# The attention loop: two half-width exponentials per step, and no gate on the step behind

## Chip, cores and metric

The kernel runs on eight cores of one Trainium2 chip, each core on one sequence of the batch, with no traffic between them. The metric is the device time of the slowest core in microseconds (us).

## What is computed

One layer: x + attention(layernorm(x)), then x + FFN(layernorm(x)). A core has 2048 tokens of 1024 features. Attention has 16 heads of 64, is causal, and adds a power-law decay to the scores:

```python
scores = jnp.einsum('bhnd,bhmd->bhnm', Q, K) / jnp.sqrt(jnp.float32(dk))
scores = scores + power_law_mask(N, DECAY_SCALE)[None, None]
attn = jax.nn.softmax(scores, axis=-1)
out = jnp.einsum('bhnm,bhmd->bhnd', attn, V)
out = out.transpose(0, 2, 1, 3).reshape(B, N, D)
return out @ Wo + bo
```

The mask is `-0.25 * log(i - j)` below the diagonal and `-inf` above it. The FFN is a complex linear layer whose weight is built from two small factors.

## The kernel before

The program is written out by hand. `P.emit(engine, ..., waits, inc)` appends an instruction to one engine's queue, with the semaphore values it waits for. Each engine runs its queue in order, so the order of the calls in the source is the order of work. The semaphores tE, aE and vE count what TensorE (PE), ScalarE (ACT) and VectorE (DVE) have finished.

The stages are: layer norm and transposes (to about 156 us), Q and K of the first pair of heads and all of V (to about 256 us), attention over eight pairs of heads with the Q and K of the next pair computed between them (to about 1775 us), then output projection, second layer norm and FFN.

Attention of a pair has S = 40 steps, `steps = [(c, mt)]`: query chunks c of 512 tokens, and for each the key tiles mt of 128 tokens up to the diagonal (4, 8, 12 and 16 of them). A step has four parts:

- `emit_ST(k)` (L567, L573): PE makes the scores of both heads for one key tile, transposed, into `stP[k % 2]`, a PSUM tile of 128x1024 with one head in each half. It waits for the exponential of step k-2, which frees the buffer.
- `emit_exp(k)` (L590): ACT writes the exponential of all 1024 columns into one of four slots of `PTb`.
- `emit_mult(k, gate)` (L604, L609): two DVE multiplies of 512 columns put the decay on, in place, one head each.
- `emit_attnV(k, pgate)` (L632, L640, L647, L653): PE adds probabilities times V into `pv` for both heads, and the row sums (a matmul with ones) into `pr`. Behind the last key tile of a chunk, DVE takes the reciprocal of `pr` (L677) and multiplies `pv` by it (L680).

Two gates go beyond what the data needs. The multiplies of step k-1 wait for the exponential of step k, and attnV of step k-2 waits for the multiplies of step k-1:

```python
                for k in range(S):
                    emit_ST(k)
                    emit_exp(k)
                    if k >= 1:
                        emit_mult(k - 1, er[k])
                    if k >= 2:
                        emit_attnV(k - 2, pgate=mrr[k - 1])
```

At the end of a pair a drain on ACT and one on DVE stand in for the step that is missing (L694, L697). Then PE goes on to Q and K of the next pair (L370). `emit_wbuild_unit` gives GpSimd (POOL) four units of the FFN weight per pair (L507, L509), which run beside the Q and K work and the first steps of a pair.

Of the kernel before, what the change touches and what calls it, by code (L numbers as in the profile page):

```python
# [10 lines left out]
AF = mybir.ActivationFunctionType  # L11
# [52 lines left out]
PARANOID = False  # L64


def build_program():
# [29 lines left out]
    P = Plan()  # L97

    with ExitStack() as TOP:
# [17 lines left out]
        vE = Sem(TOP, nc, "vE")  # L117
        aE = Sem(TOP, nc, "aE")
# [54 lines left out]
        def mask_step(step):  # L173
# [19 lines left out]
            elif step == 3:  # L193
# [7 lines left out]
               waits=[(dBq, ds_bq)])  # L201
# [63 lines left out]
        with ExitStack() as PS1:  # L265
# [4 lines left out]
            for i in range(NT + 2):  # L270
                if i < NT:
# [5 lines left out]
                        waits=wslot, inc=dX[i % 3], k=16)  # L277
# [5 lines left out]
                if 2 <= i and i - 2 < NT:  # L283
# [10 lines left out]
                    for j in range(FT):  # L294
# [3 lines left out]
                            waits=(tw if j == 0 else []),  # L298
                            inc=(tE if j == FT - 1 else None))
# [10 lines left out]
        ae_decay = mask_state["ae_decay"]  # L310
# [10 lines left out]
        PTb = attnscope.enter_context(nc.sbuf_tensor("PTb", [128, 4 * 1024], BF16))  # L321
# [4 lines left out]
        negCS = attnscope.enter_context(nc.sbuf_tensor("negCS", [128, 2], F32))  # L326
# [5 lines left out]
        stP = [pscope.enter_context(nc.psum_tensor("stP0", [128, 1024], F32)),  # L332
               pscope.enter_context(nc.psum_tensor("stP1", [128, 1024], F32))]
# [106 lines left out]
        with ExitStack() as WVS:  # L440
            WvS = WVS.enter_context(nc.sbuf_tensor("WvS", [128, FT * 512], BF16))
            for half in range(2):
                lastmm_for_dma = None
                if half == 1:
# [4 lines left out]
                    waits=([lastmm_for_dma] if lastmm_for_dma else []), inc=dWv, k=16)  # L449
                dg_wv = dWv.v  # L450
                for mt in range(NT):
                    j, pw = pool.acquire()
                    for tin in range(FT):
                        w = []
                        if tin == 0:
# [6 lines left out]
                               waits=w, inc=(tE if tin == FT - 1 else None))  # L462
                    mmrec = tE.v
                    evw = [(tE, mmrec)]
                    if mt == 0 and half == 0:
# [5 lines left out]
                                waits=evw, inc=vE)  # L471
# [71 lines left out]
        with ExitStack() as AVS:  # L543
# [7 lines left out]
            for p in range(PAIRS):  # L551
                pi = p % 2
# [4 lines left out]
                S = len(steps)  # L557
                g0 = gstep
                strec = {}
                er = {}  # L560
                mrr = {}

                def emit_ST(k):
                    c, mt = steps[k]
                    j = k % 2
                    w = [(aE, ng)] + stp_wait[j]
                    P.emit("tensor", lambda t, j=j, pi=pi, mt=mt, c=c: t.matmul(  # L567
                        stP[j][:, 0:512],
                        KTs[0:64, pi * SEQ + mt * 128:pi * SEQ + (mt + 1) * 128],
                        QTs[0:64, pi * SEQ + c * 512:pi * SEQ + (c + 1) * 512],  # L570
                        start=True, stop=True, tile_position=(0, 0)),
                        waits=w)
                    P.emit("tensor", lambda t, j=j, pi=pi, mt=mt, c=c: t.matmul(  # L573
                        stP[j][:, 512:1024],
                        KTs[64:128, pi * SEQ + mt * 128:pi * SEQ + (mt + 1) * 128],
                        QTs[64:128, pi * SEQ + c * 512:pi * SEQ + (c + 1) * 512],
                        start=True, stop=True, tile_position=(64, 0)),
                        inc=(None if PARANOID else tE))
                    if PARANOID:
                        P.emit("tensor", lambda t: t.drain(fusable=False), inc=tE)  # L580
                    strec[k] = tE.v

                def emit_exp(k):
                    j = k % 2
                    slot = (g0 + k) % 4
                    we = [(tE, strec[k])]
                    if (g0 + k - 4) in gav:
                        we.append((tE, gav[g0 + k - 4]))
                    e_ = P.emit("scalar", lambda s, j=j, slot=slot, pi=pi:
                                s.activation(PTb[:, slot * 1024:(slot + 1) * 1024],  # L590
                                             stP[j][:, 0:1024], AF.Exp,
                                             bias=negCS[:, pi:pi + 1]),
                                waits=we, inc=aE)
                    if PARANOID:
                        e_ = P.emit("scalar", lambda s: s.drain(fusable=False), inc=aE)
                    er[k] = e_
                    stp_wait[j] = [(aE, e_)]
                    exp_by_j[j] = e_

                def emit_mult(k, gate):  # L600
                    c, mt = steps[k]
                    slot = (g0 + k) % 4
                    off = 384 + c * 512 - mt * 128
                    P.emit("vector", lambda v, slot=slot, off=off: v.tensor_mul(  # L604
                        PTb[:, slot * 1024:slot * 1024 + 512],
                        PTb[:, slot * 1024:slot * 1024 + 512],
                        decayS[:, off:off + 512]),
                        waits=[(aE, gate), (aE, ae_decay)])
                    m_ = P.emit("vector", lambda v, slot=slot, off=off: v.tensor_mul(  # L609
                        PTb[:, slot * 1024 + 512:(slot + 1) * 1024],  # L610
                        PTb[:, slot * 1024 + 512:(slot + 1) * 1024],
                        decayS[:, off:off + 512]),
                        inc=vE)
                    mrr[k] = m_

                def emit_attnV(k, pgate=None):
# [70 lines left out]
                for k in range(S):  # L687
                    emit_ST(k)
                    emit_exp(k)
                    if k >= 1:  # L690
                        emit_mult(k - 1, er[k])
                    if k >= 2:
                        emit_attnV(k - 2, pgate=mrr[k - 1])
                dr = P.emit("scalar", lambda s: s.drain(fusable=False), inc=aE)  # L694
                emit_mult(S - 1, dr)
                emit_attnV(S - 2, pgate=mrr[S - 1])
                pdr = P.emit("vector", lambda v: v.drain(fusable=False), inc=vE)  # L697
                emit_attnV(S - 1, pgate=pdr)
                gstep = g0 + S
                pool.free_req[0] = (aE, exp_by_j[0]) if exp_by_j[0] else None  # L700
                pool.free_req[1] = (aE, exp_by_j[1]) if exp_by_j[1] else None
# [3 lines left out]
                if p + 1 < PAIRS:  # L705
                    negc[p + 1] = emit_qk_compute(p + 1)
                    if DEBUG_TAPS and p + 1 == PAIRS - 1:
                        P.emit("gpsimd", lambda g: g.dma_start(
                            out=taps["t_qt"], in_=QTs[:, :]),
                            waits=[(aE, negc[p + 1])], inc=dG, k=16)  # L710
# [4 lines left out]
                for _ in range(4):  # L715
# [3 lines left out]
                   waits=[(vE, aev_last)], inc=vE)  # L719
# [10 lines left out]
            waits=[(tE, attn_done_t)], inc=dWo, k=16)  # L730
# [4 lines left out]
        with nc.sbuf_tensor("bfS", [1, D], F32) as bfS:  # L735
            P.emit("sync", lambda s: s.dma_start(out=bfS[:, :], in_=dbf),
                   waits=[(tE, attn_done_t)], inc=dBf, k=16)
            ds_bf = dBf.v
            P.emit("vector", lambda v, bfS=bfS: v.tensor_copy(bfHi[:, :], bfS[:, :]),
                   waits=[(dBf, ds_bf), (vE, attn_done_v)], inc=vE)  # L740
# [5 lines left out]
               waits=[(tE, attn_done_t)], inc=dBo, k=16)  # L746
# [5 lines left out]
        with ExitStack() as PSB:  # L752
            with ExitStack() as BOS:
                psBO = BOS.enter_context(nc.psum_tensor("psBO", [1, 1024], F32))
                for ch in range(2):
                    for tin in range(FT):
                        w = []
                        if tin == 0 and ch == 0:
# [5 lines left out]
                            waits=w,  # L764
                            inc=(tE if (tin == FT - 1 and ch == 1) else None))
# [3 lines left out]
                    waits=[(tE, bo_mm), (dBo, ds_bo), (pE, wf_done),  # L769
                           (vE, attn_done_v)], inc=vE)  # L770
# [151 lines left out]
            if DEBUG_TAPS:  # L922
                P.emit("gpsimd", lambda g: g.dma_start(out=taps["t_attn"], in_=attn_outT[:, :]),
                       waits=[(dS, out_dma[NT // 2 - 1])], inc=dG, k=16)
# [40 lines left out]
def _get_program():  # L965
    if "nc" not in _NC_CACHE:
        _NC_CACHE["nc"] = build_program()
    return _NC_CACHE["nc"]
# [51 lines left out]
```

How the kernel before makes its waits and increments, by code:

```python
        def op(e, w=w, build_fn=build_fn, inc=inc, k=k):  # L37
            for (h, val) in w:
                e.wait_ge(h, val)
            ins = build_fn(e)
            if inc is not None:
                ins.then_inc(inc.h, k)
```

## Time and profile before

| what | value |
|---|---|
| time, median of 2 runs | 2145.65 us (2144.96 to 2146.34) |
| the profiled execution's own time | 2140.45 us |
| its span on the slowest core (core 3) | 2138.9 us |
| spans of all cores | 2116.9 to 2138.9 us |
| granted clock of TensorE, mean of the span | 0.619 |

The span runs from the first to the last instruction of a core. PE is a matmul, PEld a weight load. Busy time of PE is that of records which overlap and whose ends are modelled. In the groups, "128*64" is the contraction by the output rows of a matmul. "Idle before" is the engine's idle time ahead of an instruction, with what ended it. A granted clock of 1.00 is 2.4 GHz and 0.50 is 1.2 GHz.

### The profile page before, as it was taken

The numbers are of one execution on the slowest core, as the hardware profiler recorded it, in microseconds if no ns is written. First come the engines' busy times: TensorE is split into PE (matmuls) and PEld (weight loads), VectorE is DVE, ScalarE is ACT, GpSimd is POOL, SyncE is SP. The second block draws the span as 40 slices with busy tenths as digits, with TensorE's granted clock in tenths as the row PEclk, the third lists the DMA queues.
The fourth block names the chain that finished last, engine by engine and source line by source line (L and its number), as shares of the span: only waits on it lengthen the run. The fifth ranks groups of instructions, "written<-read, shape, count | busy, mean of one in ns | idle before, by whom it ended". The sixth has DMA issues, their size and how long they took to land.

```text
span 2138.9 us, 13707 instructions; the slowest of 8 cores (2116.9 to 2138.9 us)
## 1 busy us (share of the span) xinstructions
PE 955.0 (45%) x3672; PEld 275.5 (13%) x3672; DVE 693.5 (32%) x1163; ACT 422.4 (20%) x475; POOL 164.4 (8%) x128
## 2 busy tenths in 40 slices
PE   0128633543353335335333533353353334665566
PEld 0013200110010001001000100010010001221222
DVE  5543232232232223322322333232223222533342
ACT  0001022222222222222222222222222220000000
POOL 2120000020010003000100141000000000100100
PEclk9998855565565556556555655565565555777677
DMA  3240300020010002000200220000000003112111
GB/s 83 59 69 11 58 21 0 0 49 0 0 20 30 0 0 49 0 0 1 49 1 0 40 79 0 0 0 0 0 1 0 0 0 65 33 40 79 40 40 59
DMA packets 39390, 52.51 MB, mean 25 GB/s; under 512 B 21782, under 2 KB 23830, under 8 KB 39192
## 3 DMA queue, kind: packets, MB, share of 16 engines
q1 hardware_dynamic: 18520, 43.25, 6.3%
q0 software_dynamic: 20800, 8.39, 3.5%
q8 instruction: 36, 0.59, 0.1%
q14 instruction: 34, 0.28, 0.0%
HBM read 51.63 MB, written 8.39 MB: 28 GB/s over the span
## 4 chain that ended last, share of the span: by engine, by line
PE 41%; DVE 24%; ACT 15%; issue 10%; DMA 5%; DVEq 2%; POOL 1%; ACTq 1%; SPq 0%; POOLq 0%
ACT PTb L590 15%; PE pv L632 9%; PE stP L567 7%; DVE PTb L604 6%; PE pr L647 6%; PE stP L370 5%; DVE PTb L609 5%; PE psF L873 4%; DMA xrot<-x 4%; DVE recipS L677 4%; PE stP L458 3%; PE psW L806 2%; DVE stat L217 2%; POOL sqscr L215 1%; DVE cmS L404 1%
## 5 line engine op out<-in xcount | busy, mean ns | idle before, releaser
L590 ACT ACTIVATE PTb<-stP,negCS 128x1024 bf16<-128x1024 f32 x320 | 355.1, 1115 | 1007.2 <-PE stP L573 1007.2
L632 PE MATMUL pv<-PTb,V 128*64 128x512 bf16 x320 | 193.6, 605 | 802.1 <-DVE PTb L609 802.1
L604 DVE TENSOR_TENSOR PTb<-PTb,decayS 128x512 bf16<-128x512 bf16 x320 | 145.0, 453 | 914.1 <-ACT PTb L590 888.3
L653 PE MATMUL pr<-PTb,ones 128*64 128x512 bf16 x320 | 202.9, 634 | 0.0
L640 PE MATMUL pv<-PTb,V 128*64 128x512 bf16 x320 | 202.6, 633 | 0.0
L647 PE MATMUL pr<-PTb,ones 128*64 128x512 bf16 x320 | 202.5, 633 | 0.0
L567 PE MATMUL stP<-QTs,KTs 64*128 64x512 bf16 x320 | 191.0, 602 | 12.8 <-ACT PTb L590 8.0
L573 PE MATMUL stP<-QTs,KTs 64*128 64x512 bf16 x320 | 191.8, 604 | 0.0
L632 PEld LDWEIGHTS pv<-PTb,V 128*64 128x64 bf16 x320 | 40.9, 128 | 952.4 <-issue 952.4
L609 DVE TENSOR_TENSOR PTb<-PTb,decayS 128x512 bf16<-128x512 bf16 x320 | 146.3, 457 | 0.0
L677 DVE RECIPROCAL recipS<-pr 128x512 f32<-128x512 f32 x32 | 107.4, 3358 | 52.5 <-PE pr L653 52.5
L873 PE MATMUL psF<-WfS,xnT 128*128 128x512 bf16 x256 | 93.2, 529 | 0.0
L239 ACT ACTIVATE stat<-stat 128x1 f32<-128x1 f32 x32 | 6.5, 203 | 437.5 <-DVEq L234 437.5
L295 PE MATMUL psT<-identS,xnrot 128*128 128x128 bf16 x128 | 16.2, 306 | 140.3 <-DVEq L257 140.3
L806 PE MATMUL psW<-WoS,attn_outT 128*128 128x512 bf16 x256 | 69.7, 421 | 5.3 <-DVEq L775 3.8
L346 POOL DMA_DIRECT2D Wqp<-wq x8 | 7.4, 928 | 833.1 <-PE stP L370 833.1
L567 PEld LDWEIGHTS stP<-QTs,KTs 64*128 64x128 bf16 x320 | 32.0, 100 | 259.3 <-issue 258.6
L458 PE MATMUL stP<-WvS,xnT 128*128 128x512 bf16 x256 | 60.6, 403 | 10.2 <-DMA WvS<-wv 10.0
L370 PE MATMUL stP<-xnT,Wqp 128*128 128x512 bf16 x256 | 62.5, 406 | 0.0
L370 PE MATMUL stP<-xnT,Wkp 128*128 128x512 bf16 x256 | 56.6, 379 | 0.0
L399 PE MATMUL stP<-qsqT,hselS 128*2 128x512 bf16 x64 | 32.2, 531 | 48.6 <-DVEq L396 39.3
L892 DVE TENSOR_TENSOR outbuf<-psF,x 128x1024 f32<-128x1024 f32 x16 | 19.6, 1225 | 99.4 <-PE psF L883 99.4
(86 smaller groups left out, 952.4 us busy)
## 6 DMA issues: line engine op xcount, KB each, us to landing
xrot<-x SPq DMA_DIRECT2D x32, 512.0 KB, 4.4
g1b<-g1rep SPq DMA_DIRECT2D x32, 256.0 KB, 2.7
g2b<-g2rep SPq DMA_DIRECT2D x32, 256.0 KB, 3.0
out<-outbuf SPq DMA_DIRECT2D x8, 1024.0 KB, 4.9
Wqp<-wq POOLq DMA_DIRECT2D x8, 256.0 KB, 4.7
Wkp<-wk POOLq DMA_DIRECT2D x8, 256.0 KB, 6.8
WvS<-wv POOLq DMA_DIRECT2D x2, 1024.0 KB, 12.9
WoS<-wo POOLq DMA_DIRECT2D x1, 2048.0 KB, 19.7
```

The costliest lines, as they stand in the source:

```text
L370: t.matmul(stP[j][:, 0:512], Wt[:, pi * 1024 + tin * 128:pi * 1024 + (tin + 1) * 128], ftv(xnT)[:, tin, c * 512:(c + 1) * 512], start=(tin ...
L567: P.emit("tensor", lambda t, j=j, pi=pi, mt=mt, c=c: t.matmul(stP[j][:, 0:512], KTs[0:64, pi * SEQ + mt * 128:pi * SEQ + (mt + 1) * 128], ...
L573: P.emit("tensor", lambda t, j=j, pi=pi, mt=mt, c=c: t.matmul(stP[j][:, 512:1024], KTs[64:128, pi * SEQ + mt * 128:pi * SEQ + (mt + 1) * 128],
L590: s.activation(PTb[:, slot * 1024:(slot + 1) * 1024], stP[j][:, 0:1024], AF.Exp, bias=negCS[:, pi:pi + 1]),
L604: P.emit("vector", lambda v, slot=slot, off=off: v.tensor_mul(PTb[:, slot * 1024:slot * 1024 + 512], PTb[:, slot * 1024:slot * 1024 + 512] ...
L609: m_ = P.emit("vector", lambda v, slot=slot, off=off: v.tensor_mul(PTb[:, slot * 1024 + 512:(slot + 1) * 1024], PTb[:, slot * 1024 + 512:( ...
L632: t.matmul(pv[cpi][0:64, :], V[:, mt * 1024 + h0 * 64:mt * 1024 + h0 * 64 + 64], PTb[:, slot * 1024:slot * 1024 + 512], start=(mt == 0), s ...
L640: t.matmul(pv[cpi][64:128, :], V[:, mt * 1024 + h1 * 64:mt * 1024 + h1 * 64 + 64], PTb[:, slot * 1024 + 512:(slot + 1) * 1024], start=(mt ...
L647: t.matmul(pr[cpi][0:64, :], ones64[:, :], PTb[:, slot * 1024:slot * 1024 + 512], start=(mt == 0), stop=islast, tile_position=(0, 0), skip ...
L653: t.matmul(pr[cpi][64:128, :], ones64[:, :], PTb[:, slot * 1024 + 512:(slot + 1) * 1024], start=(mt == 0), stop=islast, tile_position=(0, ...
L677: rc = P.emit("vector", lambda v, cpi=cpi: v.reciprocal(recipS[:, :], pr[cpi][:, :]), waits=rcw, inc=vE)
L873: t.matmul(psF[j][:, ch * 512:(ch + 1) * 512], ftv(xnT)[:, tin, i * 128:(i + 1) * 128], WfS[:, tin * D + ch * 512:tin * D + (ch + 1) * 512 ...
```

## The change

The exponential of a step is issued as two instructions of 512 columns, one head each. The first multiply of step k waits for the first half of its own step's exponential, the second multiply for the second half. The multiplies of step k are emitted in iteration k, no longer in iteration k+1. attnV of step k-2 waits for the multiplies of step k-2 alone. The two drains at the end of a pair are gone.

```diff
@@ -558,6 +558,7 @@
                 g0 = gstep
                 strec = {}
                 er = {}
+                erh = {}
                 mrr = {}

                 def emit_ST(k):
@@ -586,18 +587,22 @@
                     we = [(tE, strec[k])]
                     if (g0 + k - 4) in gav:
                         we.append((tE, gav[g0 + k - 4]))
-                    e_ = P.emit("scalar", lambda s, j=j, slot=slot, pi=pi:
-                                s.activation(PTb[:, slot * 1024:(slot + 1) * 1024],
-                                             stP[j][:, 0:1024], AF.Exp,
+                    eh = P.emit("scalar", lambda s, j=j, slot=slot, pi=pi:
+                                s.activation(PTb[:, slot * 1024:slot * 1024 + 512],
+                                             stP[j][:, 0:512], AF.Exp,
                                              bias=negCS[:, pi:pi + 1]),
                                 waits=we, inc=aE)
-                    if PARANOID:
-                        e_ = P.emit("scalar", lambda s: s.drain(fusable=False), inc=aE)
+                    e_ = P.emit("scalar", lambda s, j=j, slot=slot, pi=pi:
+                                s.activation(PTb[:, slot * 1024 + 512:(slot + 1) * 1024],
+                                             stP[j][:, 512:1024], AF.Exp,
+                                             bias=negCS[:, pi:pi + 1]),
+                                inc=aE)
                     er[k] = e_
+                    erh[k] = eh
                     stp_wait[j] = [(aE, e_)]
                     exp_by_j[j] = e_

-                def emit_mult(k, gate):
+                def emit_mult(k):
                     c, mt = steps[k]
                     slot = (g0 + k) % 4
                     off = 384 + c * 512 - mt * 128
@@ -605,12 +610,12 @@
                         PTb[:, slot * 1024:slot * 1024 + 512],
                         PTb[:, slot * 1024:slot * 1024 + 512],
                         decayS[:, off:off + 512]),
-                        waits=[(aE, gate), (aE, ae_decay)])
+                        waits=[(aE, erh[k]), (aE, ae_decay)])
                     m_ = P.emit("vector", lambda v, slot=slot, off=off: v.tensor_mul(
                         PTb[:, slot * 1024 + 512:(slot + 1) * 1024],
                         PTb[:, slot * 1024 + 512:(slot + 1) * 1024],
                         decayS[:, off:off + 512]),
-                        inc=vE)
+                        waits=[(aE, er[k])], inc=vE)
                     mrr[k] = m_

                 def emit_attnV(k, pgate=None):
@@ -687,15 +692,11 @@
                 for k in range(S):
                     emit_ST(k)
                     emit_exp(k)
-                    if k >= 1:
-                        emit_mult(k - 1, er[k])
+                    emit_mult(k)
                     if k >= 2:
-                        emit_attnV(k - 2, pgate=mrr[k - 1])
-                dr = P.emit("scalar", lambda s: s.drain(fusable=False), inc=aE)
-                emit_mult(S - 1, dr)
-                emit_attnV(S - 2, pgate=mrr[S - 1])
-                pdr = P.emit("vector", lambda v: v.drain(fusable=False), inc=vE)
-                emit_attnV(S - 1, pgate=pdr)
+                        emit_attnV(k - 2)
+                emit_attnV(S - 2)
+                emit_attnV(S - 1)
                 gstep = g0 + S
                 pool.free_req[0] = (aE, exp_by_j[0]) if exp_by_j[0] else None
                 pool.free_req[1] = (aE, exp_by_j[1]) if exp_by_j[1] else None
```

The first place is ACT at the start of the first pair of heads. `negCS` is the bias of the exponential, `stP0` and `stP1` are the two score buffers. Before:

```order
L428 ACTIVATE negCS<-stP0 128x1 [waits tE]
L590 ACTIVATE PTb<-stP0,negCS 128x1024 [waits tE]
L590 ACTIVATE PTb<-stP1,negCS 128x1024 [waits tE]
L590 ACTIVATE PTb<-stP0,negCS 128x1024 [waits tE]
L590 ACTIVATE PTb<-stP1,negCS 128x1024 [waits tE]
```

And now:

```order
L428 ACTIVATE negCS<-stP0 128x1 [waits tE]
L591 ACTIVATE PTb<-stP0,negCS 128x512 [waits tE]
L596 ACTIVATE PTb<-stP0,negCS 128x512
L591 ACTIVATE PTb<-stP1,negCS 128x512 [waits tE]
L596 ACTIVATE PTb<-stP1,negCS 128x512
```

Each step has two instructions in the place of one; only the first of them waits.

The second place is DVE around the first reciprocal of the program, which ends the first query chunk of the first pair. `pr0` and `pv0` are the row sums and the product of that chunk. Before:

```order
L604 TENSOR_TENSOR PTb<-PTb,decayS 128x512 [waits aE]
L609 TENSOR_TENSOR PTb<-PTb,decayS 128x512
L677 RECIPROCAL recipS<-pr0 128x512 [waits tE]
L680 TENSOR_TENSOR attn_outT<-pv0,recipS 128x512 [waits vE]
L604 TENSOR_TENSOR PTb<-PTb,decayS 128x512 [waits aE]
```

And now:

```order
L609 TENSOR_TENSOR PTb<-PTb,decayS 128x512 [waits aE]
L614 TENSOR_TENSOR PTb<-PTb,decayS 128x512 [waits aE]
L682 RECIPROCAL recipS<-pr0 128x512 [waits tE]
L685 TENSOR_TENSOR attn_outT<-pv0,recipS 128x512 [waits vE]
L609 TENSOR_TENSOR PTb<-PTb,decayS 128x512 [waits aE]
```

The second multiply now waits for ACT too. The reciprocal has moved one step back: ten multiplies (steps 0 to 4) stood ahead of it, now twelve (steps 0 to 5). On PE the order of the matmuls is as it was.

## Rows read from the trace of the kernel before

**Rows 1.** The page: shares of the chain that ended last.

```profile
PE 41%; DVE 24%; ACT 15%; issue 10%; DMA 5%; DVEq 2%; POOL 1%; ACTq 1%; SPq 0%; POOLq 0%
```

**Rows 2.** The waits: who waited for whom, us in total, times, longest.

```profile
DVE PTb L604 <- ACT PTb L590: 888.3, 275, 4.1
PE pv L632 <- DVE PTb L609: 802.1, 304, 5.6
```

**Rows 3.** Timeline, one attention step: start, us, engine, line [idle before, what ended it].

```profile
603.41 0.61 PE L573 MATMUL stP<-QTs,KTs 64*128 64x512 bf16 x1
604.17 1.11 ACT L590 ACTIVATE PTb<-stP,negCS 128x1024 bf16<-128x1024 f32 x1 [2.84 <-PE stP L573]
605.46 0.42 DVE L604 TENSOR_TENSOR PTb<-PTb,decayS 128x512 bf16<-128x512 bf16 x1 [3.19 <-ACT PTb L590]
605.80 0.42 DVE L609 TENSOR_TENSOR PTb<-PTb,decayS 128x512 bf16<-128x512 bf16 x1
606.37 0.60 PE L632 MATMUL pv<-PTb,V 128*64 128x512 bf16 x1 [2.35 <-DVE PTb L609]
...
607.36 0.60 PE L567 MATMUL stP<-QTs,KTs 64*128 64x512 bf16 x1
```

**Rows 4.** Windows: stretch, us, busy PE, PEld, DVE, ACT, POOL, PEclk, DMA.

```profile
256.60:1775.00 1518.40, 641.07 (x2430) 154.21 (x2427) 445.28 (x801) 397.61 (x397) 93.53 (x82) 0.54 0.06 13
599.41:607.36 7.95, 3.25 (x14) 0.63 (x12) 1.52 (x4) 2.23 (x2) 0.00 (x0) 0.50 0.01 2
...
613.02:616.02 3.00, 3.00 (x10) 1.07 (x9) 2.75 (x1) 0.00 (x0) 0.00 (x0) 0.50 0.00 0
616.02:627.70 11.68, 11.68 (x56) 5.28 (x55) 1.29 (x2) 4.81 (x7) 0.00 (x0) 1.00 0.00 0
...
642.46:807.18 164.72, 63.74 (x240) 13.12 (x241) 44.77 (x86) 44.39 (x40) 5.05 (x4) 0.50 0.03 10
1807.00:1817.00 10.00, 10.00 (x24) 2.61 (x23) 1.38 (x2) 0.00 (x0) 1.70 (x1) 0.50 0.06 6
```

**Rows 5.** Groups by line: operation, tiles, count, busy us, mean ns.

```profile
L590 ACT ACTIVATE PTb<-stP,negCS 128x1024 bf16<-128x1024 f32 x320 | 355.1, 1115 | 1007.2 <-PE stP L573 1007.2
L381 ACT ACTIVATE QTs<-stP,bq8S 128x512 bf16<-128x512 f32 x32 | 22.0, 688 | 82.0 <-PE stP L370 80.2 <-DVE attn_outT L680 1.8
```

**Rows 6.** Timeline at the start of a pair's attention: three exponentials back to back.

```profile
643.25 3.13 ACT L590 ACTIVATE PTb<-stP,negCS 128x1024 bf16<-128x1024 f32 x3 [1.01 <-PE stP L573]
...
644.51 0.58 PE L567 MATMUL stP<-QTs,KTs 64*128 64x512 bf16 x1 [0.98 <-ACT PTb L590]
```

**Rows 7.** Timeline at a pair's end and the Q projection behind it.

```profile
611.15 0.63 PE L632 MATMUL pv<-PTb,V 128*64 128x512 bf16 x1
...
612.00 0.63 PE L632 MATMUL pv<-PTb,V 128*64 128x512 bf16 x1
...
612.43 0.63 PE L647 MATMUL pr<-PTb,ones 128*64 128x512 bf16 x1
...
613.02 8.54 PE L370 MATMUL stP<-xnT,Wqp 128*128 128x512 bf16 x32
...
620.04 0.69 ACT L381 ACTIVATE QTs<-stP,bq8S 128x512 bf16<-128x512 f32 x1 [1.04 <-PE stP L370]
```

**Rows 8.** Timeline at a reciprocal inside a pair.

```profile
663.20 3.36 DVE L677 RECIPROCAL recipS<-pr 128x512 f32<-128x512 f32 x1 [1.38 <-PE pr L653]
...
666.66 0.69 DVE L680 TENSOR_TENSOR attn_outT<-pv,recipS 128x512 bf16<-128x512 f32 x1
667.27 0.42 DVE L604 TENSOR_TENSOR PTb<-PTb,decayS 128x512 bf16<-128x512 bf16 x1
```

**Rows 9.** Timeline: a multiply beside a POOL instruction, early in a pair.

```profile
652.37 1.26 POOL L507 TENSOR_TENSOR g1b<-g1b,g2b 128x512 f32<-128x512 f32 x1 [4.76 <-DMA g2b<-g2rep]
652.41 1.50 DVE L609 TENSOR_TENSOR PTb<-PTb,decayS 128x512 bf16<-128x512 bf16 x1
```

## The prediction

> **What bounds the kernel now.** I read the shares of the chain first: PE, DVE and ACT all stand on it with 41, 24 and 15% [rows 1]. A path that passes through three engines in turn is a sign that they work one after another and not beside each other. The list of waits says the same: DVE waits 888 us for the exponential, PE waits 802 us for the multiplies [rows 2]. The timeline shows one step of the loop as a closed ring [rows 3]. The score matmul starts at 603.41, the exponential at 604.17 (0.76 later), the multiplies at 605.46 (1.11 of exponential and 0.18 of hand-over), the second multiply ends at 606.22, attnV starts at 606.37, and the next score matmul at 607.36. That is 3.95 us per step. Nothing in it overlaps, because the multiplies wait for the exponential of the newer step, and attnV for those multiplies. In the windows two such steps (7.95 us) have ACT busy for 2.23 and DVE for 1.52 [rows 4]: each engine idles for more than two thirds of the time.
>
> The attention stage takes 1518.4 us of the span [rows 4]. In it lie seven blocks of Q and K work, from L370 at 613.02 [rows 7] to the start of the next pair's attention at 642.46 [rows 4], 29.4 us each. So attention of a pair takes (1518.4 - 7 x 29.4) / 8 = 164.1 us; the window of one pair has 164.7 [rows 4].
>
> **What the change removes.** Of the ring only true dependencies are left. In PE's queue the order stays: scores of step k, attnV of step k-2. But attnV of k-2 now waits for multiplies that are two steps old, so PE does not wait for the exponential it has just fed. The loop becomes a pipeline whose step is that of the slowest engine, or of the chain through the two score buffers.
>
> ACT first. Three whole exponentials in a row take 3.13 us [rows 6] and one takes 1.115 [rows 5], so one follows another after (3.13 - 1.115) / 2 = 1.01 us: 0.11 is overlapped. No row shows two half exponentials in a row. A 512-column ACTIVATE with bias takes 0.688 [rows 5]. With the same overlap a half costs 0.58 and a step 1.16; with none it costs 1.376. A cost below nothing is excluded, since a step was 1.01 as one instruction. I take 1.16, because the overlap was measured on the same instruction at another width, and use 1.18 with some jitter. The Trainium skill, "ScalarE: Activation LUTs" (What ACT_TABLE_LOAD costs), gives about 280 ns plus 0.833 ns per column for such an ACTIVATE and an overlap of 93 ns back to back; by that, an estimate, a step is 2 x 0.61 = 1.23 us. The row of 688 ns is 19 ns under its 707; its figure would add some 9 us to my sum (0.07 on 16 steps of eight pairs).
>
> PE next. Its cost depends on the clock. At 0.50, attnV follows attnV after 0.85 us (611.15 to 612.00) [rows 7], and the two score matmuls of a step, which run side by side on the two halves of the array's rows, are half of that, 0.43. Between kinds of matmul there is a gap: from the last ones-matmul to L370 it is 0.59 and not 0.43 [rows 7], so 0.16 for each change of kind, two per step. A step is 0.85 + 0.43 + 0.32 = 1.60 us at 0.50. At 1.00, eight matmuls take 0.69 + 1.04 = 1.73 us [rows 7], 0.216 each; a step is 3 x 0.216 and two gaps of about 0.1, so 0.85. Hence PE sets the step at the low clock (1.60) and ACT at the high one (1.18).
>
> DVE needs 0.34 + 0.42 = 0.76 per step [rows 3] and has room. The score buffers close at 0.76 + 0.58 + 0.69 + 0.14 = 2.17 us for two steps [rows 3, 5, 6], under two steps of either kind. The added wait of the second multiply holds up what is queued behind it, the next multiplies and the reciprocal, by no more than the second half of the exponential.
>
> **What is late next: the reciprocal.** DVE's queue is held from 663.20 to 667.27 by the reciprocal and its product, 4.07 us [rows 8]. It stands behind the multiplies of step K+2, where K ends a chunk. So the multiplies of K+3 come 4.07 us later, and PE, which has the scores up to K+5 to do, then stops at attnV of K+3. From the score matmul of step K+2 to that attnV: 0.76 to the exponential, 1.27 for its halves, 0.60 to the end of the multiply, 4.07, 0.76 for two multiplies, 0.14 to PE, together 7.6 us (7.3 at the high clock, with shorter matmuls). Three of a pair's four reciprocals stand there; the fourth lies beside Q and K work.
>
> **The clock.** In attention it is 0.50 throughout (the window from 642.46) [rows 4]. In the Q and K block it goes to 1.00 after some 3 us of unbroken matmuls, and stays (the window from 616.02) [rows 4]. But in the last stage it stayed at 0.50 for a stretch of 10 us whose records are solidly busy, from 1807 [rows 4]. So dense work does raise it, at once or late. After the change PE runs dense at the low clock (1.28 of 1.60 us is streaming), so I expect a rise about 5 us behind each start. At the high clock PE has pauses of about 0.3 us per step, which I expect it to survive; at a reciprocal it stands still for 3 to 4 us, and there I expect it to fall again.
>
> **The sum for a pair.** Stretches are counted between the attnV that a reciprocal holds up. First: step 5's scores come at 6.97 (2.17 for the third score matmul, 1.60 for each further one), plus 7.6 is 14.5 at the low clock; with a rise on the way 14.0. Second: 1.0 us to the next scores, four more steps up to K+2, 7.3: with the first two steps at 1.60 and the others at about 1.25, 14.0. Third: 1.0, eight steps (three at 1.60, five at 1.18), 7.3, is 19.0. Last: 1.0, ten steps (three and seven), 1.77 for the exponential, 0.75 for the multiply and the hand-over, 0.5 for the last attnV, is 17.1. POOL work beside the first steps stretches a multiply from 0.42 to 1.50 us [rows 9]; a few of these per pair, mostly covered by DVE's room: 1.5. Together 65.6 us against 164.1.
>
> Eight pairs save 8 x 98.5 = 788 us. A block of Q and K that starts at the high clock saves half of its first 3 us (the window from 613.02) [rows 4], 7 x 1.5 = 10. The profiled execution took 2140.45 us (a span of 2138.9 and 1.55 around it): 2140.45 - 798 = 1342. Timed runs have a median 5 us higher, so I put the forecast at **1345 us**, 37% below before. All other stages are as they were.
>
> **The rivals.**
> - *The clock stays at 0.50 in all of attention.* For it: the 10 us at 1807, and an attention whose matmuls use half of the array's rows or columns each. Against it: the rise in the Q and K block starts from four dense attnV. Stretches are then 14.5, 15.0, 21.4 and 20.8, with POOL 73.2 us per pair: 2140.45 - 8 x 90.9 = 1413 us.
> - *The clock stays at 1.00 through the reciprocals.* For it: it holds through shorter pauses. Against it: the still stands of 3 to 4 us. The first stretch is then set by ACT: step 5's exponential starts at 0.5 + 5 x 1.16 = 6.3, and 1.27 + 0.60 + 4.07 + 0.76 + 0.14 later, at 13.1, the held attnV. The others are 12.5, 17.2 and 15.3; with POOL 59.6: 2140.45 - 8 x 104.5 - 10 = 1294 us.
> - *Half exponentials do not overlap.* A step of 1.376 at the high clock, 0.2 more on some 16 steps of a pair: 26 us, 1369 us. For it: no row shows them in a row; against it: whole ones do overlap.
> - *The change does not do what it says*: some wait still ties a step to its own exponential. Then the ring stays at about 3.8 us, and the time within 2% or a little below. Against it: the order on PE and the waits as listed.
> - *Slower.* The ring stays, the halves do not overlap and the first multiply finds no cover: 0.76 + 1.376 + 0.18 + 0.76 + 0.15 + 0.99 = 4.22 us per step, 0.27 more on 320 steps, 86 us, 2227 us. It decides as soon as a step costs more than the 3.95 of now; I see no wait that would close the ring.
>
> **How the numbers follow.** The forecast has 0.52, the low clock throughout 0.20, the high clock throughout 0.16, no overlap 0.08, the ring kept at its old length 0.02, slower 0.02. The range of 1275 to 1430 takes in the first four with 15 to 20 us beyond the outer ones for the sizes of gaps and stalls. About 2% is what a measurement of this kernel can tell from no change. Faster by more has 0.96, the same 0.02, slower 0.02.
>
> **What the changed profile would show.** Right: the ACT groups of 512 columns at 0.69 us, with starts 0.58 apart; the waits of PE for DVE down from 802 us to under 100, left at reciprocals; steps of 1.6 us where the clock is 0.50 and near 1.2 where it is 1.00; a pair in 60 to 70 us. Wrong: steps near 3.9 us, or attnV waiting for the multiply in every step.

## The result and the profile after

The changed kernel takes 1332.25 us (median of 9 runs, 1326.52 to 1346.19) against 2144.27 us for the kernel before (8 runs beside them). The ratio is 0.6213, with a 95% interval of 0.62 to 0.6225: 38% less. The highest time here, as in e1, is of an execution in which the cores of one die ran at a lower granted clock (0.80 to 0.81 here, 0.82 in the others); the ratios leave such executions out. The forecast was 1345 us with a range of 1275 to 1430. The profiled execution took 1333.01 us, with a span of 1331.5 us on core 1.

The page of the kernel after: span, shares of the chain, and the groups that answer to [rows 5] and to the multiplies and attnV of [rows 2].

```profile
span 1331.5 us, 14331 instructions; the slowest of 8 cores (1310.4 to 1331.5 us)
...
PE 40%; DVE 23%; issue 12%; ACT 12%; DMA 8%; DVEq 3%; POOL 2%; SPq 0%; ACTq 0%; POOLq 0%
...
L591 ACT ACTIVATE PTb<-stP,negCS 128x512 bf16<-128x512 f32 x320 | 229.0, 716 | 199.9 <-PE stP L574 199.3
L637 PE MATMUL pv<-PTb,V 128*64 128x512 bf16 x320 | 146.2, 457 | 141.1 <-DVE PTb L614 127.5
L596 ACT ACTIVATE PTb<-stP,negCS 128x512 bf16<-128x512 f32 x320 | 229.9, 718 | 0.0
```

The records of the exponentials now add up to 459 us where they were 355 (they overlap one another), and yet the kernel is 812 us shorter. Busy time of an engine said nothing here; the idle time ahead of it did. It went from 1007 us to 200, of which 73 are one wait ahead of the first pair. The shares of the chain hardly moved from [rows 1]; they do not show that the engines now overlap.

The waits of the kernel after, who waited for whom, us in total, times, longest:

```profile
PE pv L637 <- DVE PTb L614: 127.5, 77, 4.8
DVE PTb L609 <- ACT PTb L591: 117.8, 214, 2.6
```

In [rows 2] these were 802 us in 304 waits and 888 us in 275. PE now waits for the multiplies in 77 of 320 steps.

The timeline of the kernel after, one step at the high clock:

```profile
463.36 0.73 ACT L591 ACTIVATE PTb<-stP,negCS 128x512 bf16<-128x512 f32 x1
463.61 0.42 DVE L614 TENSOR_TENSOR PTb<-PTb,decayS 128x512 bf16<-128x512 bf16 x1
463.65 0.37 PE L568 MATMUL stP<-QTs,KTs 64*128 64x512 bf16 x1
...
463.93 0.73 ACT L596 ACTIVATE PTb<-stP,negCS 128x512 bf16<-128x512 f32 x1
464.18 0.38 PE L637 MATMUL pv<-PTb,V 128*64 128x512 bf16 x1
...
464.26 0.42 DVE L609 TENSOR_TENSOR PTb<-PTb,decayS 128x512 bf16<-128x512 bf16 x1 [0.22 <-ACT PTb L591]
...
464.50 0.74 ACT L591 ACTIVATE PTb<-stP,negCS 128x512 bf16<-128x512 f32 x1
...
464.81 0.37 PE L568 MATMUL stP<-QTs,KTs 64*128 64x512 bf16 x1
```

The ring of [rows 3] is gone: all three engines work at the same time. From score matmul to score matmul it is 1.16 us where it was 3.95, from one first half exponential to the next 1.14. ACT has no idle time in its rows and sets the pace.

The timeline of the kernel after at a reciprocal, which answers to [rows 8]:

```profile
466.26 3.35 DVE L682 RECIPROCAL recipS<-pr 128x512 f32<-128x512 f32 x1
...
468.49 0.80 ACT L596 ACTIVATE PTb<-stP,negCS 128x512 bf16<-128x512 f32 x1
...
470.32 0.42 DVE L609 TENSOR_TENSOR PTb<-PTb,decayS 128x512 bf16<-128x512 bf16 x1
...
471.22 0.61 PE L637 MATMUL pv<-PTb,V 128*64 128x512 bf16 x1 [3.71 <-DVE PTb L614]
...
472.22 0.60 PE L568 MATMUL stP<-QTs,KTs 64*128 64x512 bf16 x1
...
472.76 0.63 PE L637 MATMUL pv<-PTb,V 128*64 128x512 bf16 x1
...
472.99 0.69 ACT L591 ACTIVATE PTb<-stP,negCS 128x512 bf16<-128x512 f32 x1 [3.70 <-PE stP L574]
```

DVE is held for 4.06 us. PE stands still for 3.71, ACT for 3.70. When PE starts again its matmuls last 0.60 to 0.63 and not 0.37 to 0.40: it runs at the low clock, with 1.54 us per step (471.22 to 472.76).

Windows of the kernel after, in the columns of [rows 4]: the third pair, the sixth, one block of Q and K, the 3 us behind that reciprocal, and the 6.8 us behind those.

```profile
441.90:505.40 63.50, 44.51 (x236) 11.20 (x237) 47.15 (x86) 47.56 (x80) 5.23 (x4) 0.83 0.07 23
717.60:788.50 70.90, 44.51 (x238) 10.83 (x240) 57.12 (x86) 48.43 (x80) 32.57 (x26) 0.81 0.22 71
...
321.00:349.20 28.20, 18.99 (x79) 6.98 (x78) 12.11 (x16) 6.09 (x11) 6.88 (x6) 0.80 0.27 43
...
471.20:474.20 3.00, 2.98 (x12) 0.60 (x12) 1.57 (x5) 1.21 (x2) 0.00 (x0) 0.50 0.00 0
474.20:481.00 6.80, 6.04 (x38) 1.68 (x36) 4.75 (x12) 6.53 (x13) 0.00 (x0) 0.99 0.01 2
```

A pair takes 61.4 to 65.2 us, the sixth 70.9. Here the clock rises 3 us after PE starts again (behind the other reciprocals of this core after 3 to 6 us), and stays through PE's short pauses until the next reciprocal.

### The profile page after: what moved, and what is told of

It is laid out like the page before. It is cut to its first block, busy times and chain, and to the rows that moved or that the text cites. A ratio compares the mean times of both kernels' runs of the same rounds, so it can differ in the third digit from the quotient of the medians.

```text
span 1331.5 us, 14331 instructions; the slowest of 8 cores (1310.4 to 1331.5 us)
## 1 busy us (share of the span) xinstructions
PE 806.8 (61%) x3672; PEld 260.1 (20%) x3672; DVE 715.0 (54%) x1163; ACT 449.7 (34%) x795; POOL 166.9 (13%) x128
## 4 chain that ended last, share of the span: by engine, by line
PE 40%; DVE 23%; issue 12%; ACT 12%; DMA 8%; DVEq 3%; POOL 2%; SPq 0%; ACTq 0%; POOLq 0%
ACT PTb L591 10%; PE stP L370 9%; PE psF L874 7%; DMA xrot<-x 6%; DVE recipS L682 6%; PE stP L458 4%; PE stP L568 4%; PE pv L637 4%; PE psW L807 3%; DVE stat L217 3%; PE pr L652 3%; DVE PTb L614 3%; DVE cmS L404 2%; POOL sqscr L215 2%; DVE stat L231 2%
## 5 line engine op out<-in xcount | busy, mean ns | idle before, releaser
L591 ACT ACTIVATE PTb<-stP,negCS 128x512 bf16<-128x512 f32 x320 | 229.0, 716 | 199.9 <-PE stP L574 199.3
L637 PE MATMUL pv<-PTb,V 128*64 128x512 bf16 x320 | 146.2, 457 | 141.1 <-DVE PTb L614 127.5
L596 ACT ACTIVATE PTb<-stP,negCS 128x512 bf16<-128x512 f32 x320 | 229.9, 718 | 0.0
L609 DVE TENSOR_TENSOR PTb<-PTb,decayS 128x512 bf16<-128x512 bf16 x320 | 149.5, 467 | 118.0 <-ACT PTb L591 117.8
L614 DVE TENSOR_TENSOR PTb<-PTb,decayS 128x512 bf16<-128x512 bf16 x320 | 152.8, 478 | 18.3 <-ACT PTb L596 1.3
L568 PE MATMUL stP<-QTs,KTs 64*128 64x512 bf16 x320 | 143.3, 453 | 16.6 <-ACT PTb L596 9.2
L645 PE MATMUL pv<-PTb,V 128*64 128x512 bf16 x320 | 151.4, 473 | 0.0
L574 PE MATMUL stP<-QTs,KTs 64*128 64x512 bf16 x320 | 145.3, 459 | 0.0
L658 PE MATMUL pr<-PTb,ones 128*64 128x512 bf16 x320 | 144.2, 450 | 0.0
L652 PE MATMUL pr<-PTb,ones 128*64 128x512 bf16 x320 | 143.8, 449 | 0.0
L637 PEld LDWEIGHTS pv<-PTb,V 128*64 128x64 bf16 x320 | 35.9, 112 | 243.1 <-issue 243.1
L458 PE MATMUL stP<-WvS,xnT 128*128 128x512 bf16 x256 | 59.7, 398 | 12.5 <-DMA WvS<-wv 12.3
L215 POOL TENSOR_TENSOR sqscr<-x 128x1024 f32<-128x1024 f32 x16 | 30.3, 1892 | 278.4 <-DVE stat L217 240.7
L399 PE MATMUL stP<-qsqT,hselS 128*2 128x512 bf16 x64 | 32.6, 547 | 48.6 <-DVEq L396 39.3
L822 DVE TENSOR_TENSOR x<-psW,xrot 128x512 f32<-128x512 f32 x32 | 21.6, 689 | 70.6 <-PE psW L816 37.9
```

The source lines that it names most:

```text
L591: s.activation(PTb[:, slot * 1024:slot * 1024 + 512], stP[j][:, 0:512], AF.Exp, bias=negCS[:, pi:pi + 1]),
L596: s.activation(PTb[:, slot * 1024 + 512:(slot + 1) * 1024], stP[j][:, 512:1024], AF.Exp, bias=negCS[:, pi:pi + 1]),
L637: t.matmul(pv[cpi][0:64, :], V[:, mt * 1024 + h0 * 64:mt * 1024 + h0 * 64 + 64], PTb[:, slot * 1024:slot * 1024 + 512], start=(mt == 0), s ...
L645: t.matmul(pv[cpi][64:128, :], V[:, mt * 1024 + h1 * 64:mt * 1024 + h1 * 64 + 64], PTb[:, slot * 1024 + 512:(slot + 1) * 1024], start=(mt ...
L652: t.matmul(pr[cpi][0:64, :], ones64[:, :], PTb[:, slot * 1024:slot * 1024 + 512], start=(mt == 0), stop=islast, tile_position=(0, 0), skip ...
L658: t.matmul(pr[cpi][64:128, :], ones64[:, :], PTb[:, slot * 1024 + 512:(slot + 1) * 1024], start=(mt == 0), stop=islast, tile_position=(0, ...
```

## The experiments

**e1: one exponential, new gates.** Both multiplies of a step wait for it.

```diff
-                    eh = P.emit("scalar", ... PTb[:, slot * 1024:slot * 1024 + 512], stP[j][:, 0:512] ...)
-                    e_ = P.emit("scalar", ... PTb[:, slot * 1024 + 512:(slot + 1) * 1024], stP[j][:, 512:1024] ...)
+                    e_ = P.emit("scalar", ... PTb[:, slot * 1024:(slot + 1) * 1024], stP[j][:, 0:1024] ...)
...
-                    erh[k] = eh
+                    erh[k] = e_
```

> The changed kernel with the exponential undivided again (one instruction of 1024 columns; both multiplies of a step wait for it). Theory (the gain comes from the gates, dividing the exponential adds little): at the high clock a step is bound by exponential, multiplies, attnV and the score matmul three steps on, about 3.26 / 3 = 1.09 us, in place of 1.155 bound by ACT; each reciprocal stop is 0.2 longer, each pair starts 0.4 later; the sums nearly cancel: 1320 to 1335 us. Rival (dividing is what lets DVE start in time, 0.43 us of every step): 1332 + 320 x 0.43 = 1470 us.

Measured: 1338.63 us (1335.22 to 1353.94, 4 runs), ratio to before 0.6238 (0.6214 to 0.6263), which overlaps with that of the changed kernel. The timeline of this kernel at the high clock:

```profile
404.85 3.13 ACT L591 ACTIVATE PTb<-stP,negCS 128x1024 bf16<-128x1024 f32 x3 [0.17 <-PE stP L574]
...
407.05 0.38 PE L632 MATMUL pv<-PTb,V 128*64 128x512 bf16 x1 [0.34 <-DVE PTb L609]
...
408.15 3.13 ACT L591 ACTIVATE PTb<-stP,negCS 128x1024 bf16<-128x1024 f32 x3 [0.17 <-PE stP L574]
```

Three steps take 3.30 us, 1.10 each, as the chain over three steps had it. ACT now idles 0.17 in three steps, because attnV waits 0.34 for the multiplies. The time came out 4 us above what I had given it. The rival's 1470 us is excluded: dividing the exponential has no measurable part in the gain.

**e2: divided exponential, old gates.** The multiplies, the loop and the drains are as before; only `emit_exp` is that of the changed kernel.

> The kernel before with the exponential divided, gates, order and drains as before. Theory: the ring of 3.95 us per step stays and grows by what the two halves take more, 0.57 + 0.69 - 1.115 = 0.15 us: 4.10 us per step, 320 x 0.15 = 48 us, 2190 us. Rival (dividing brings part of the gain by itself): well under 2100 us.

Measured: 2188.03 us, ratio 1.0204 (1.0165 to 1.0244): longer than before, clear of no change, though not clearly by more than 2%. The timeline of this kernel, one step:

```profile
601.80 0.60 PE L567 MATMUL stP<-QTs,KTs 64*128 64x512 bf16 x1
...
604.00 0.43 DVE L609 TENSOR_TENSOR PTb<-PTb,decayS 128x512 bf16<-128x512 bf16 x1 [3.34 <-ACT PTb L595]
...
604.90 0.61 PE L637 MATMUL pv<-PTb,V 128*64 128x512 bf16 x1 [2.50 <-DVE PTb L614]
...
605.90 0.60 PE L567 MATMUL stP<-QTs,KTs 64*128 64x512 bf16 x1
```

The ring is 4.10 us, 0.15 longer than in [rows 3]. So this half of the edit, made alone, has the other sign.

**e3: one old gate put back.**

```diff
-                        emit_attnV(k - 2)
-                emit_attnV(S - 2)
+                        emit_attnV(k - 2, pgate=mrr[k - 1])
+                emit_attnV(S - 2, pgate=mrr[S - 1])
```

> The changed kernel, but attnV of step k-2 waits for the multiplies of step k-1, one of the two old gates put back. Theory: attnV waits for an exponential that is one step old; two steps are exponential 1.27, multiply 0.60, hand-over 0.14, attnV to scores 1.0, scores to exponential 0.76 = 3.76 us at the low clock, 1.88 per step; attnV stands in the waits of nearly every step, the clock mostly stays at 0.50, a pair takes about 90 us: 1500 to 1560 us; were the clock to rise, 1.53 per step and about 1435 us. Rival (one gate alone keeps the ring closed): above 2000 us. Rival (this gate costs nothing, the other one did it all): 1332 us.

Measured: 1497.51 us (one run), 3 us under the range given. The timeline of this kernel over two steps, and the windows of its third and fifth pair:

```profile
407.17 0.69 ACT L591 ACTIVATE PTb<-stP,negCS 128x512 bf16<-128x512 f32 x1 [3.15 <-PE stP L574]
...
409.11 0.60 PE L637 MATMUL pv<-PTb,V 128*64 128x512 bf16 x1 [0.56 <-DVE PTb L614]
...
410.87 0.69 ACT L591 ACTIVATE PTb<-stP,negCS 128x512 bf16<-128x512 f32 x1 [0.90 <-PE stP L574]
```

```profile
480.70:567.40 86.70, 62.14 (x238) 12.52 (x240) 47.98 (x86) 50.35 (x80) 5.05 (x4) 0.50 0.05 16
710.00:790.80 80.80, 55.01 (x237) 11.94 (x239) 45.63 (x86) 50.35 (x80) 2.14 (x2) 0.62 0.04 14
```

Two steps take 3.70 us, 1.85 each, where the sum had 1.88. The clock stays at 0.50 for the whole of the third pair; in the seven others it is at 1.00 for a part, and their means are 0.54 to 0.66. A gate that is one step too new thus goes with two losses here: the wait itself, and matmuls at the low clock for most of the attention. How much each is worth was not separated. Only this one of the two gates was tried alone.

**e4: the reciprocal made cheap.** `v.reciprocal(recipS, pr)` becomes `v.tensor_copy(recipS, pr)`.

> The changed kernel with each reciprocal replaced by a copy of the row sums (the division is left out: products are multiplied by the sums). The DVE instruction goes from 3.35 to about 0.69 us. Theory (the reciprocal stops PE for some 3.5 us and drops its clock): the stops in a pair nearly vanish (under 1 us each), the clock stays at 1.00 from the first rise of a pair to its end; 24 x (2.7 + 1.5) = 100 us less, about 1232 us. Rival (the stop matters, the clock falls for other reasons): 24 x 2.7 = 65 us less, 1267 us, with low clock still in the middle of pairs. Rival (loop bound by throughput, the stops are filled): within 20 us of 1332.

Measured: 1249.7 us (one run), 83 us less than the changed kernel. Waits and windows of this kernel (its second pair, that pair from 11 us on, and its sixth pair):

```profile
PE pv L637 <- DVE PTb L614: 66.9, 84, 2.2
```

```profile
337.80:390.50 52.70, 40.54 (x238) 11.19 (x240) 39.84 (x86) 46.98 (x80) 5.15 (x4) 0.92 0.08 26
...
349.00:390.00 41.00, 33.48 (x206) 9.58 (x206) 31.78 (x76) 39.12 (x68) 0.00 (x0) 1.00 0.05 15
...
663.10:726.70 63.60, 43.99 (x238) 10.96 (x240) 51.83 (x86) 48.68 (x80) 28.94 (x23) 0.82 0.25 78
```

PE waits for the multiplies no longer than 2.2 us, and in the second pair the clock stays at 1.00 from its first rise to the end. So it does in six of the eight pairs; in the fourth it falls once more and in the sixth three times, beside POOL's work. The falls of the other six pairs were thus those of the reciprocals, but POOL's work can bring one too. The gain is 17 us short of the theory's 100, of which each pair was to have 12.5: the sixth got only 7 us shorter and the fourth 9. The six others got 11 to 12 us shorter; there a copy and a product of 0.69 us each still hold DVE, and ACT idles up to 0.9 us behind them.

**e5: attnV three steps behind.** Nothing is left out; only the slack grows.

```diff
-                    if k >= 2:
-                        emit_attnV(k - 2)
-                emit_attnV(S - 2)
-                emit_attnV(S - 1)
+                    if k >= 3:
+                        emit_attnV(k - 3)
+                for kk in range(S - 3, S):
+                    emit_attnV(kk)
```

> The changed kernel with attnV three steps behind the scores in place of two (same four slots of PTb). It takes no work away; it lets the multiplies be one step later before PE stops. Theory (the loss at a reciprocal is DVE's 4.07 us less the slack that PE's order gives): each of the 24 stops is one step, 1.15 us, shorter: 28 us less, 1304 us; down to 1270 us where the clock then stays up. Rival (the stop is set by something other than the lag, say DVE's throughput): 1325 to 1340 us.

Measured: 1301.88 us (one run). Waits of this kernel, and its timeline at the first reciprocal of its third pair:

```profile
PE pv L637 <- DVE PTb L614: 83.6, 48, 4.9
```

```profile
447.16 3.35 DVE L682 RECIPROCAL recipS<-pr 128x512 f32<-128x512 f32 x1
...
452.12 0.60 PE L637 MATMUL pv<-PTb,V 128*64 128x512 bf16 x1 [3.79 <-DVE PTb L614]
...
453.65 0.64 PE L637 MATMUL pv<-PTb,V 128*64 128x512 bf16 x1
```

The total is that of the theory, but not all of it came by its way. Seventeen of PE's 24 stops are a step shorter, 2.5 to 2.6 us where they were 3.6 to 3.7. The others, at the first reciprocal of the first four pairs (one of them is shown) and in the sixth pair, where POOL works, are together no shorter. The 24 stops lost 17 us, from 89 to 72. PE's waits for the multiplies lost 44 us in all, so 27 of these lie elsewhere: in the sixth pair, at the starts of the first four, and in short waits just ahead of reciprocals. The clock still falls: behind this stop attnV follows attnV after 1.53 us.

**e6: attnV six steps behind, eight slots.** As above with 6 for 3, `PTb` of 8 x 1024 columns, and the exponential waiting for the attnV of eight steps ago.

> The changed kernel with attnV six steps behind and eight slots of PTb. The slack of some 5 us is longer than the 4.07 us of a reciprocal. Theory: no stop of PE at reciprocals, clock at 1.00 from the first rise of a pair to its end, a pair in about 51 us against 64, except the sixth, where twelve POOL units fill DVE: about 1235 us (1215 to 1250). Rival (DVE's throughput is the bound): above 1290 us. Rival (the clock falls within a pair whatever PE does): about 1265 us, with low clock in the middle of pairs.

Measured: 1217.41 us (4 runs), ratio 0.5672 (0.5661 to 0.5684). Waits of this kernel, the window of its sixth pair, and that pair from 13 us on:

```profile
PE pv L637 <- DVE PTb L614: 4.3, 5, 1.4
```

```profile
644.90:694.50 49.60, 40.22 (x238) 10.94 (x238) 46.55 (x86) 46.83 (x80) 24.00 (x13) 0.87 0.23 70
...
657.60:694.50 36.90, 30.84 (x204) 9.02 (x202) 36.05 (x68) 35.53 (x62) 18.95 (x9) 1.00 0.20 65
```

PE's waits for the multiplies fall from 127.5 to 4.3 us. In all eight pairs the clock stays at 1.00 from its first rise to the end, though the reciprocals are there at their full 3.35 us (three of them in the last window): what it fell with was PE's stop behind a reciprocal. With DVE busy for 46 of 49 us, DVE's work is not what kept a pair at 64 us; the order in which others waited for it was. I had expected the sixth pair to stay long, at over 60 us. It takes 49.6: the slack takes up POOL's share too. The other pairs take 49 us and not 51. Both together are the 18 us below the forecast.

**e7: the same with one exponential.** e6 with the edit of e1.

> e6 with the exponential undivided. With this slack the later start of the multiplies costs nothing, and ACT needs 1.01 us per step in place of 1.155. Theory: a pair is then bound about equally by ACT (40 x 1.01) and DVE (40 x 0.67 + 3 x 4.07 and POOL's share, 43 us): 47 to 48 us, 24 us less than e6, about 1210 us. Rival (dividing is of use even here, because DVE starts earlier): not under e6.

Measured: 1198.56 us (4 runs), ratio 0.5587 (0.5578 to 0.5595), 19 us under e6, the interval well apart. With slack the undivided exponential is the better one. Its waits and the window of its sixth pair:

```profile
PE pv L632 <- DVE PTb L609: 21.0, 24, 2.0
```

```profile
636.70:685.30 48.60, 40.88 (x236) 10.81 (x236) 45.26 (x86) 41.12 (x40) 23.42 (x13) 0.86 0.23 71
```

The later start of the multiplies is not quite free: PE waits 21.0 us for them where it was 4.3 in e6, and in five pairs the clock falls once more, for 3.4 us, behind a wait of 1.6 to 2 us.

**e8: and POOL's units spread out.** In e7 the first unit of each of the last two pairs waits for that pair's K projection.

```diff
-                for _ in range(4):
-                    emit_wbuild_unit()
+                for u_ in range(4):
+                    emit_wbuild_unit(wslot_gate[p % 2] if (u_ == 0 and p >= 6) else None)
```

> e7 with the POOL weight units of the last two pairs held back to their own pair (the first of four waits for that pair's K projection), so that the sixth pair has four units in place of twelve. Theory (POOL's instructions stretch the multiplies, and twelve of them make DVE the bound of the sixth pair): that pair falls from over 60 us to about 49, the last two grow by 1 to 2: 8 to 12 us less than e7. Rival (the sixth pair is longer for another reason): no difference from e7.

Measured: 1196.64 us (4 runs), ratio 0.5576 (0.5562 to 0.559), which is that of e7 within the intervals. The theory's starting point was wrong for this kernel: the sixth pair of e7 took 48.6 us and not over 60. This says nothing of the changed kernel, which has no such slack; hence the next run. e7 and e8 are the fastest versions, 10% under the changed kernel.

**e9: POOL's units spread out in the changed kernel.** The same edit, made in the changed kernel.

> The changed kernel with the POOL weight units of the last two pairs held back to their own pair, nothing else. Theory (the sixth pair is longer because twelve POOL units run beside it and stretch multiplies that have no slack here): the sixth pair falls from 71 us to 63 to 65, the seventh and eighth grow from 62 to 63 or 64; 3 to 5 us less in all, 1328 us, which shows in the pairs and not in the time. Rival (the sixth pair is longer for a reason of its own): it stays near 71 us.

Measured: 1331.95 us (one run). Windows of the sixth and the eighth pair of this kernel:

```profile
715.50:779.10 63.60, 44.42 (x238) 11.18 (x239) 47.50 (x86) 47.83 (x80) 5.26 (x4) 0.84 0.05 15
899.50:965.90 66.40, 46.23 (x236) 11.12 (x237) 49.09 (x86) 48.29 (x80) 13.52 (x12) 0.79 0.04 14
```

The sixth pair falls from 70.9 to 63.6 us, the eighth grows from 61.4 to 66.4, more than the theory's 64, and the seventh from 61.9 to 63.2. POOL's work beside a pair is what makes it longer, and moving it only moves the loss. One time cannot show a difference of a microsecond or two.

**e10: the drains put back.** ACT's drain ahead of the last multiply of a pair and DVE's ahead of the last attnV.

```diff
+                    if k == S - 1:
+                        er[k] = P.emit("scalar", lambda s: s.drain(fusable=False), inc=aE)
                     emit_mult(k)
...
-                emit_attnV(S - 1)
+                pdr = P.emit("vector", lambda v: v.drain(fusable=False), inc=vE)
+                emit_attnV(S - 1, pgate=pdr)
```

> The changed kernel with the two drains at the end of a pair put back (ACT's ahead of the last multiplies, DVE's ahead of the last attnV). Theory (they cost a short hand-over each, which my sum left at nothing): from the start of the last half exponential to the last attnV 0.2 to 0.6 us more in each of eight pairs, 2 to 5 us, 1335 us. Rival (a drain holds an engine until everything behind it is written, over 1 us): 1345 us or more.

Measured: 1331.9 us (one run). The timeline of this kernel at a pair's end, from the last half exponential to the last attnV:

```profile
410.73 0.80 ACT L596 ACTIVATE PTb<-stP,negCS 128x512 bf16<-128x512 f32 x1
...
412.29 0.38 PE L637 MATMUL pv<-PTb,V 128*64 128x512 bf16 x1 [0.62 <-DVEq L701]
```

And that of the changed kernel:

```profile
412.56 0.82 ACT L596 ACTIVATE PTb<-stP,negCS 128x512 bf16<-128x512 f32 x1
...
414.05 0.38 PE L637 MATMUL pv<-PTb,V 128*64 128x512 bf16 x1 [0.54 <-DVE PTb L614]
```

1.56 us with drains, 1.49 without. Over all 64 pair ends of the eight cores the medians are 1.56 and 1.47: 0.09 us a pair, under 1 us in all. The theory had two to seven times as much; both are far below what the time can show.

## Why the prediction was right

**The ring and the gates.** Confirmed. The ring of 3.95 us became a pipeline of 1.16. One gate put back gave 1.85 us per step (e3), both left in place kept the ring (e2). With both gates the kernel takes 2144 us with the whole exponential and 2188 with the divided one (e2), without them 1339 (e1) and 1332: the gain is that of the gates. The rival in which a wait still ties a step to its own exponential is out, and so is the slower one: it needed the ring to stay, as in e2, where a step is 4.10 us.

**ACT sets the step at the high clock, at 1.16.** Confirmed: 1.16 from score matmul to score matmul. The overlap taken from whole exponentials holds for halves, 0.57 from start to start, 1.14 for two. The estimate of 1.23 us from the figures of the Trainium skill, "ScalarE: Activation LUTs" (What ACT_TABLE_LOAD costs), is 6 to 8% more than the trace has; the measurement decides. The rival without overlap (1.376) is out.

**PE sets it at the low clock, at 1.60.** Right in kind, 0.06 too high: 1.54 in the rows. The gap between kinds of matmul is 0.15 after attnV (471.22 to 472.22 is 1.00 with 0.85 of streaming) but 0.11 after the scores (472.22 to 472.76 is 0.54 with 0.43). I had taken 0.16 for both.

**The reciprocal is late next.** Confirmed by e4, e5 and e6: cheap, or covered by more slack, it frees 83, 30 and 115 us. The stand of PE was priced at 3 to 4 us. It is 3.6 to 3.8 in 18 of 24 stops; in the six others, where POOL works, it is 2.0 to 4.8.

**The clock.** It rises within a pair and falls at the reciprocals, as forecast; e4 and e6 show the fall to be that of PE's stop behind them. The rivals with one level throughout are out: 0.83 is the mean of the third pair, 0.81 that of the sixth. The run at the low clock behind a reciprocal, which I gave 5 us, is 3 us in the rows above, and 3 to 6 us, 4.4 in the mean, on this core; about two steps lie in it and not three. At the start of a pair the clock rises 6 to 9 us behind the first score matmul, where I had 5.

**The sum for a pair.** I had 65.6 us, and the mean is (710.2 - 7 x 28.2) / 8 = 64.1, from the first pair's start at 257.8 to the last one's end at 968.0. By stretches, the mean of the seven pairs besides the sixth: 15.6, 13.5, 18.2 and 16.5 us (the last attnV of 0.56 included) against 14.0 plus 1.5 of POOL, 14.0, 19.0 and 17.1. The second to the fourth stretch are shorter by 0.5 to 0.8 each, and errors of opposite sign meet in them. The mis-sized term is the steps: the eight of the third stretch took 9.7 us where I had 10.7, the ten of the last 12.1 where I had 13.1. The ways behind them were too short: from the score matmul of K+2 to the held attnV 7.55 us where I had 7.3, from the last score matmul to the end of the pair 3.5 where I had 3.0. That the sum meets the time within 1% is thus in part luck. The first stretch and POOL's share together came out as given, but POOL is uneven: the sixth pair has most of twelve units beside it, the last two none, and the sixth takes 7 us more (e9), which the sum did not see. The trace of before could have told: there too the sixth pair takes 174 us and the others 162 to 165. With 28.2 and not 27.9 us for a block of Q and K, the parts add up to some 10 us less than my sum; the profiled execution is 9 us below 1342.

**One sign I gave was too strict.** PE's waits for DVE were to be under 100 us, left at reciprocals. They are 127.5 in 77 waits. The 24 stops explain some 89. Of the 39 that are left, some 10 stand at the starts of the first four pairs and 12 in the sixth pair, where POOL stretches multiplies to 1.5 us; the rest are waits of about 0.5 us, at the ends of pairs and just ahead of reciprocals.

**The drains** I priced at nothing, without a word. They are 0.09 us a pair.

## What to carry to other kernels

When several engines alternate on the chain and each waits most of the time, write one step down as a ring and ask of each gate how old the data is that it waits for: two steps of age made a pipeline, one step gave 1.85 us in place of 1.16, none gave 3.95. Once the ring is open, look for the one long instruction in the in-order queue of the engine with spare time; slack of its own length in the order of the others (six steps here) gave 115 us, more than the 83 of making that instruction cheap. Dividing an instruction to start the next engine early paid nowhere here: alone it cost 2%, in the open pipeline it did nothing measurable, and with slack it cost 19 us.

## What was not expected of the hardware

- The records of back-to-back half exponentials grow from 0.69 to 0.82 us in a row while their starts stay 0.57 us apart. The mean of the group (716 ns) is neither the cost of one nor the pace; the distance between starts is.
- The granted clock stayed at 0.50 (1.2 GHz) for a whole pair of 86.7 us in e3, the third, with matmuls in every step, while the same steps of the fifth pair ran partly at 1.00 (2.4 GHz). In e4 it stayed at 1.00 for 41 us, with short pauses in every step. Why a pair stays at one level or the other is not shown.
